# Attention projections: key tiles before query tiles, two other score banks for them, and the row-maximum products moved one place on

**Profile.** One profiled execution on the slowest core, in us unless ns is written; L12 is line 12 of the kernel. 1 busy time (PEld: TensorE's weight loads), 2 busy tenths in 40 slices (PEclk: granted clock), 3 DMA queues, 4 the chain that ended last, 5 costly groups with the idle time before them and its releaser, 6 DMA issues.

```text
span 2611.4 us, 38379 instructions
## 1 busy us (share of the span) xinstructions
PE 2560.1 (98%) x13876; PEld 1703.7 (65%) x13876; DVE 1556.2 (60%) x1911; ACT 997.6 (38%) x1185; POOL 1225.9 (47%) x621
## 2 busy tenths in 40 slices
PE   7999999999799999999999999999999999999998
PEld 6887888887565575566557555755665575557545
DVE  6454555554646755674566477556745764675565
ACT  3332233332344434443443444344434434442443
POOL 3330000000157737655575577376565755771762
PEclk8999999999899999999999999999999999999999
DMA  5431111103311050123024120501230241103001
GB/s 190 137 102 47 48 64 64 64 32 113 113 57 82 17 202 25 81 89 130 26 96 163 63 81 17 202 25 81 89 130 31 91 169 50 81 17 113 17 17 65
DMA packets 64191, 214.26 MB, mean 82 GB/s; under 512 B 9153, under 2 KB 9153, under 8 KB 63169
## 3 DMA queue, kind: packets, MB, share of 16 engines
q1 hardware_dynamic: 49504, 159.41, 16.6%
q0 software_dynamic: 14560, 52.96, 5.5%
HBM read 141.05 MB, written 71.30 MB: 81 GB/s over the span
## 4 chain that ended last, share of the span: by engine, by line
PE 94%; DVE 3%; ACT 2%; issue 1%; POOL 1%; ACTq 0%; DVEq 0%; POOLq 0%
PE psum L1403 18%; PE psum L1387 18%; PE psum L1161 17%; PE psum L1347 14%; PE psum L1180 7%; PE psum L1357 6%; PE psum L1204 4%; PE psum L1232 3%; PE psum L1417 2%; PE psum L1278 1%; ACT a_all L720 1%; PE psum L1172 1%; PE psum L1439 1%; PE psum L1292 1%; DVE r_all L773 1%
## 5 line engine op out<-in xcount | busy, mean ns | idle before, releaser
L534 POOL TENSOR_TENSOR a_all<-a_all 128x1024 f32<-128x1024 f32 x441 | 1052.5, 2387 | 578.9 <-ACT a_all L720 541.1
L988 DVE TENSOR_REDUCE small<-psum 128x2 f32<-128x1024 f32 x512 | 627.8, 1226 | 366.3 <-PE psum L1357 365.6
L720 ACT ACTIVATE a_all<-psum 128x1024 f32<-128x1024 f32 x512 | 497.2, 1023 | 507.1 <-PE psum L1387 497.4
L1387 PE MATMUL psum<-r_all 64*128 64x512 f32 x4096 | 520.8, 393 | 4.3 <-ACT a_all L720 2.9
L1403 PE MATMUL psum<-a_all 128*64 128x512 f32 x2048 | 495.7, 605 | 0.0
L1161 PE MATMUL psum<-r_all 128*128 128x512 f32 x1920 | 454.7, 395 | 6.9 <-DVE r_all L1053 5.8
L1387 PEld LDWEIGHTS psum<-r_all 64*128 64x128 f32 x4096 | 381.4, 185 | 103.5 <-ACT a_all L720 24.8
L1161 PEld LDWEIGHTS psum<-r_all 128*128 128x128 f32 x1920 | 359.8, 190 | 101.4 <-DVE r_all L860 10.2
L1347 PE MATMUL psum<-r_all 128*128 128x512 f32 x1536 | 371.2, 398 | 5.4 <-DVE r_all L1070 5.4
L1347 PEld LDWEIGHTS psum<-r_all 128*128 128x128 f32 x1536 | 284.0, 189 | 103.6 <-issue 19.3
L1403 PEld LDWEIGHTS psum<-a_all 128*64 128x64 f32 x2048 | 124.2, 136 | 235.1 <-issue 173.6
(11 more groups left out here) (128 smaller groups left out, 1752.9 us busy)
## 6 DMA issues: line engine op xcount, KB each, us to landing
r_all<-w_dram SPq DMA_DIRECT2D x48, 1024.0 KB, 5.0
xn_dram<-a_all POOLq DMA_DIRECT2D x56, 512.0 KB, 4.5
r_all<-xn_dram SPq DMA_DIRECT2D x7, 4096.0 KB, 14.7
a_all<-y_dram SPq DMA_DIRECT2D x9, 2048.0 KB, 8.3
a_all<-x SPq DMA_DIRECT2D x16, 1024.0 KB, 6.4
y_dram<-a_all SPq DMA_DIRECT2D x16, 1024.0 KB, 4.2
out<-a_all SPq DMA_DIRECT2D x32, 512.0 KB, 3.9
w_dram<-a_all POOLq DMA_DIRECT2D x16, 512.0 KB, 3.0
```

What stands on the lines that cost most here:

```text
L534: pool.tensor_tensor(p_sum[:, :, cols], probs[:, 0, :, cols] if i == 1 else p_sum[:, :, cols], probs[:, i % SLOTS, :, cols], ALU.add).then ...
L720: act.activation(probs[:, i % SLOTS, :, cols], psum[half][:, :, :], ACT.Exp, scale=SCALE).then_inc(probs_ready, 1)
L988: dve.reduce_max(max2[:, :, tile, half], psum[3][:, :, :], AX_X).then_inc(work_free, 2)
L1387: last = pe.matmul(psum[half][:, h], k[rows_], q[rows_], start=(t == 0), stop=(t == 3))
```

**Old kernel.**

| | before |
|---|---|
| median of 3 runs | 2611.92 us |
| profiled execution, its own time | 2612.87 us |
| its span | 2611.4 us |
| TensorE busy | 2560.1 us (98%) |
| VectorE busy | 1556.2 us (60%) |
| ScalarE busy | 997.6 us (38%) |
| GpSimd busy | 1225.9 us (47%) |
| share of the chain that ended last: TensorE, VectorE, ScalarE | 94%, 3%, 2% |
| mean granted TensorE clock | 0.992 |

**Reference program.**

```python
xn = _group_norm(x, gamma, beta)                 # 8 x 512 x 1024
qkv = einsum('oc,bcl->bol', w_qkv, xn) + b_qkv
q, k, v = split(qkv, 3, axis=1)                  # 8 heads of 64 channels each
weight = einsum('bct,bcs->bts', q * scale, k * scale)
weight = softmax(weight, axis=-1)                # 1024 x 1024 for each head
a = einsum('bts,bcs->bct', weight, v)
hid = einsum('oc,bcl->bol', w_proj, a) + b_proj
return x + hid
```

**Change tried.**

- The projection tiles come as key half 0, key half 1, query half 0, query half 1 (before: queries, then keys). The key halves go into `psum[0][:, 1]` and `psum[2][:, 0]`, with semaphores of their own; the query halves go through the work banks. Before, the first three went through the work banks and the fourth into `psum[2][:, 0]`.
- The 16 maximum products shift by one place: the first came before the first scores and comes behind them; the last came before the last weighing and comes behind it.
- ScalarE's copy of the sums and its high parts of `hid` come one or two tiles later, the sums on TensorE too; VectorE turns to the maxima first in every pair. The waits of the weight loads are on the last high part, and so one eviction later.

```diff
@@ -211,11 +211,12 @@
         y_loaded = [sem("y_loaded0"), sem("y_loaded12"), sem("y_loaded3")]
+        k_full = [sem("k_full0"), sem("k_full1")]
+        k_free = [sem("k_free0"), sem("k_free1")]
         v_first_full, v_first_done = sem("v_first_full"), sem("v_first_done")
         turn_full, turn_read = sem("turn_full"), sem("turn_read")
-        fourth_full, fourth_free = sem("fourth_full"), sem("fourth_free")
         next_norm_ready = sem("next_norm_ready")
@@ -255,21 +256,27 @@
+        def k_bank(half):
+            return psum[2 * half][:, 1 - half]
-        WORK0 = QK + 2 * MAXES
-        NEXT = QK - 1 + 2 * MAXES
+        Q_OF, K_OF = 0, 1
+        QK_ORDER = ((K_OF, 0), (K_OF, 1), (Q_OF, 0), (Q_OF, 1))
+        WORK0 = QK - NH + 2 * MAXES
+        NEXT = QK - NH + 2 * MAXES
         WORK = PAIRS * NEXT + NT + CT * NH
-            return b * PAIRS + p + 1
+            return (b * PAIRS + p + 2) * QK
@@ -667,7 +674,7 @@
             for i in range(QK):
-                qk_hi(0, 0, i)
+                qk_hi(0, 0, i, 0)
             for i in range(NT):
@@ -682,12 +689,12 @@
                         if more:
-                            qk_hi((p + 1) % PAIRS, par, i, pairs + 1 if i == QK - 1 else None)
-                        if p >= 2 and i == 0:
+                            qk_hi((p + 1) % PAIRS, par, i, pairs + 1)
+                        if p and i == 2:
+                            copy_sums(b, p - 1)
+                        if p >= 2 and i == 2:
                             for h in range(NH):
                                 hid_hi(b, p - 2, h)
-                        if p and i == 1:
-                            copy_sums(b, p - 1)
                     for i in range(NT):
@@ -969,16 +976,16 @@
-            def qk_lo(pair, par, i, count, fourth=False):
-                ps = psum[2][:, 0] if fourth else work.next()[1]
-                of_k, cols = i // 2, slice(i % 2 * HALF, (i % 2 + 1) * HALF)
-                to = (q_hl, k_hl)[of_k]
-                dve.wait_ge(qk_hi_done, count + i + 1)
+            def qk_lo(pair, par, i, made):
+                of, half = QK_ORDER[i]
+                ps = k_bank(half) if of == K_OF else work.next()[1]
+                to, cols = (q_hl, k_hl)[of], slice(half * HALF, (half + 1) * HALF)
+                dve.wait_ge(qk_hi_done, made * QK + i + 1)
                 dve.scalar_tensor_tensor(out=to[:, par, LO, cols], in0=ps,
-                                         scalar=bqkv_c[:, of_k * CT + pair:of_k * CT + pair + 1],
+                                         scalar=bqkv_c[:, of * CT + pair:of * CT + pair + 1],
                                          in1=f(to[:, par, HI, cols]), op0=ALU.add,
-                                         op1=ALU.subtract).then_inc(fourth_free if fourth else work_free, 1)
+                                         op1=ALU.subtract).then_inc(k_free[half] if of == K_OF else work_free, 1)
@@ -1082,21 +1089,19 @@
                     def next_qk(i):
                         if more:
-                            qk_lo((p + 1) % PAIRS, par, i, (pairs + 1) * QK, i == QK - 1)
-                    if p:
-                        next_qk(0)
+                            qk_lo((p + 1) % PAIRS, par, i, pairs + 1)
                     max_rows(pairs)
-                    if not p:
-                        next_qk(0)
+                    next_qk(0)
                     if p >= 2:
                         for h in range(NH):
                             normalise(b, p - 2, h)
                     next_qk(1)
+                    next_qk(2)
                     if p >= 2:
                         for h in range(NH):
                             hid_lo(b, p - 2, h)
-                    next_qk(2)
+                    next_qk(3)
                     if p == 0 and stage:
@@ -1108,8 +1113,6 @@
                             max_tile(m)
-                            if m == 0:
-                                next_qk(QK - 1)
                             if p and m % 2:
@@ -1338,15 +1341,16 @@
-            def qk_tile(slot, i, before=lambda j: None, fourth=False):
-                piece, cols = i // 2, slice(i % 2 * HALF, (i % 2 + 1) * HALF)
-                to = psum[2][:, 0] if fourth else next_tile()
+            def qk_tile(slot, i, before=lambda j: None):
+                of, half = QK_ORDER[i]
+                cols = slice(half * HALF, (half + 1) * HALF)
+                to = k_bank(half) if of == K_OF else next_tile()
                 for j in range(CT):
                     for k, (w, m) in enumerate(THREE):
-                        last = pe.matmul(to, w_s[:, slot, piece, w, j], xn[:, m, j, cols], start=(j == 0 and k == 0),
+                        last = pe.matmul(to, w_s[:, slot, of, w, j], xn[:, m, j, cols], start=(j == 0 and k == 0),
                                          stop=(j == CT - 1 and k == 2))
-                last.then_inc(fourth_full if fourth else work_full, 1)
+                last.then_inc(k_full[half] if of == K_OF else work_full, 1)
@@ -1366,7 +1370,7 @@
                                       for j in range(CT) for w, m in THREE]).then_inc(work_full, 1)
-            def scores(pairs, par, i):
+            def scores(pairs, par, i, more):
                 keys = slice(i * P, (i + 1) * P)
                 for half in range(NH):
@@ -1375,6 +1379,9 @@
                         pe.wait_ge(turn_read, pairs + 1)
+                        if more:
+                            pe.wait_ge(k_free[0], pairs + 2)
                     if i == 0 and half == 1:
@@ -1397,7 +1404,7 @@
-                            pe.wait_ge(fourth_free, pairs + 1)
+                            pe.wait_ge(k_free[1], pairs + 2)
                     for h in range(2):
@@ -1423,17 +1430,17 @@
             pe.wait_ge(ws_loaded[1], 16)
             for i in range(QK):
-                if i < NH:
-                    qk_tile(1, i, lambda j: pe.wait_ge(xn_lo_done, i * CT + j + 1))
-                else:
-                    qk_tile(1, i)
+                half = QK_ORDER[i][1]
+                qk_tile(1, i, lambda j: pe.wait_ge(xn_lo_done, half * CT + j + 1))
             pe.wait_ge(wv1_loaded, 16)
             rows_made = 0
                 if i >= CT:
                     pe.wait_ge(v_first_done, i - CT + 1)
+                elif i == 1:
+                    pe.wait_ge(k_free[0], 1)
                 for j in range(CT):
                     for k, (w, m) in enumerate(THREE):
@@ -1463,10 +1470,10 @@
                                     pe.wait_ge(xn_loaded, (b + 1) * 16)
-                            if i == QK - 1:
+                            if i == 1:
                                 pe.wait_ge(o_ready, ONE + pairs)
-                            qk_tile(p % 2, i, fourth=i == QK - 1)
+                            qk_tile(p % 2, i)
@@ -1474,9 +1481,9 @@
                         made[0] += 1
                         if more:
-                            if m % NT == 0:
-                                pe.wait_ge(qk_hi_done, (pairs + 1) * QK + QK - (1 if m == 0 else 0))
+                            if m == 0:
+                                pe.wait_ge(qk_hi_done, (pairs + 2) * QK)
                             max_tile(1 - par, m)
@@ -1485,18 +1492,18 @@
                         next_qk(0)
                     next_qk(1)
+                    next_qk(2)
                     if p:
                         sums(pairs - 1)
-                    for i in range(2, QK):
-                        next_qk(i)
-                    next_max()
+                    next_qk(3)
                     for i in range(NT):
-                        scores(pairs, par, i)
+                        scores(pairs, par, i, more)
                         next_max()
                         if i:
                             next_max()
                     weigh(b, p, NT - 1, more)
+                    next_max()
                     assert made[0] == MAXES
                 if last:
                     sums(b * PAIRS + PAIRS - 1, True)
```

More of the change, by code:

```diff
@@ L407, in _ @@
             load_y(1, True)
-            sp.wait_ge(work_full, QK)
+            sp.wait_ge(qk_hi_done, QK)
             load_stream(1, 4)
             def batch1(b, last, stage):
-                sp.wait_ge(fourth_full, qk_used(b, 0))
+                sp.wait_ge(qk_hi_done, qk_used(b, 0))
                 load_stream(0, 6)
-                sp.wait_ge(fourth_full, qk_used(b, 1))
+                sp.wait_ge(qk_hi_done, qk_used(b, 1))
                 load_stream(1, 10 if last else 0)
@@ L418, in batch1 @@
                     load_y(b + 2)
-                sp.wait_ge(fourth_full, qk_used(b, 2))
+                sp.wait_ge(qk_hi_done, qk_used(b, 2))
                 load_stream(0, 8)
@@ L425, in batch1 @@
                     sp.dma_start(f(xn), f(xn_dram[b + 1])).then_inc(xn_loaded, 16)
-                    sp.wait_ge(fourth_full, qk_used(b, 3))
+                    sp.wait_ge(qk_hi_done, qk_used(b, 3))
                     load_stream(1, 10)
```

(10 more changed lines are left out.)

**Predicted.** TensorE, busy 98% of the span, was taken to bound the kernel; 2611.9 + 10.6 (waits at image ends) + 0.5 (allowance between pairs) gave 2623.0 us, slower, range 2618.5 to 2629.

**Outcome.** Slower: a run takes 0.76% more time than it did.

The changed kernel takes 2631.49 us, the median of four runs (2631.25 to 2633.73), against 2612.15 us for the kernel before in four runs beside it. The ratio is 1.0076 with a 95% interval of 1.0059 to 1.0094: slower by 19.3 us, where 11.1 us had been forecast.

What follows compares the result with a forecast made beforehand.

Steps and rivals of the forecast that it cites:

- a wait for a bank at the end of each image: Value tile starts 1.94 us behind the last maximum product instead of 0.43: 1.51 us in seven of eight images, 10.6 us.
- the signal: At an image's end, between the reduction's end and the value tile's start: 0.1 us.
- the allowance for the boundary between pairs of heads: Between pairs, turning of the maxima and first maximum product both just fit; 0.5 us allowed in all.
- the strongest way to a faster kernel: Projections straight to scores, weighing over a product to projections: 0.35 us less in 31 pairs, giving 2612 us; within 0.2%: 0.12.
- the last image: Left out of the wait at image ends, since it makes no maxima at its end.
- The order of the keys and the idle bank: Projection tiles: saving put at nothing, since TensorE waited for neither bank before.

**Why the prediction was wrong.**

The main cause of the loss was foreseen, and is shown: a wait for a bank at the end of each image. The changed kernel puts the last maximum product directly ahead of the first value tile of the next image, which needs the bank that this product has just filled. TensorE waits for VectorE's reduction seven times for 1.4 us. With the first two value tiles in other, free banks, and nothing else altered, the kernel took 2621.65 us in place of 2631.49: 9.8 us of the 19.3. The prediction had put this at 10.6 us, by 1.51 us a time; the trace has 1.46 (1.89 against 0.43 from the product to the tile), since the signal that it had put at 0.1 us took 0.05.

The step that failed is the allowance for the boundary between pairs of heads. The prediction checked two things there, that the maxima are joined before TensorE turns them and that the last query tile is split before the first maximum product needs it, and wrote: "Both just fit; I allow 0.5 us in all". Both did fit. The turning of the maxima never waits there, and the first maximum product finds its banks read with 0.4 us to spare (1553.07 against 1553.45). But the allowance counted only waits, and a boundary got 0.20 us longer without one: the first scores, straight behind a projection tile, take 1.96 us where they took 1.86, and the last maximum product takes 0.43 us behind the last weighing where the first one had taken 0.33 between projections and scores. Over 31 pairs that is 6.2 us; 0.1 us of it comes back in each of the seven stretches over an image's end (91.96 against 91.88 us once the wait is gone), which leaves about 5.5, where 0.5 had been allowed. The prediction named this very passage, from projections straight to scores and from the weighing over a product to projections, as the strongest way to a faster kernel, by 0.35 us a pair; the sign came out the other way.

The cause that the runs point to is one more change of the shape of the weights on TensorE in each pair. Before, a boundary ran 128x64 (last weighing), 128x128 (projections), 128x64 (sums), 128x128, 64x128 (product and scores): four changes. After, a product stands behind the last weighing: 128x64, 64x128 (product), 128x128, 128x64, 128x128, 64x128 (scores): five. Splitting the sums into two halves, with the same products and only two more changes of shape, made a pair 0.33 us longer, 0.17 us a change, and the kernel took 2638.49 us in place of 2631.49. That is 0.17 of the 0.20 us; the few hundredths left are open. Leaving out one product of a pair gives the same price another way: without one between two weighings, where it brings two changes, a pair took 0.59 us less, and without one between projections and scores, where it brings none, 0.24 us less. The 0.24 is also what two such matmuls take in a row of sixteen (1.86 us), so to interrupt a row without a change of shape costs next to nothing. With the products moved but the old order and banks kept, the scores straight behind the projections took the same 1.96 us, and so they did in the old order with only fifteen products, all of them behind the first scores. So the key tiles have no part in it.

The trace also shows what goes with a change. These are the weight loads (PEld) around the first scores: the scores' and the next product's in the kernel after, then the scores' in the kernel before.

```profile
1551.49 1.69 PEld L1394 LDWEIGHTS psum<-r_all 64*128 64x128 f32 x16 [0.36 <-issue]
1553.22 0.19 PEld L1361 LDWEIGHTS psum<-r_all 64*128 64x128 f32 x2
```

```profile
1542.87 1.81 PEld L1387 LDWEIGHTS psum<-r_all 64*128 64x128 f32 x16
```

In the kernel after the scores follow weights of 128x128, and their first load starts at 1551.49, together with their first matmul and not ahead of it. The load of the product behind them, of the same shape, starts at 1553.22, 0.23 us ahead of its matmul at 1553.45. In the kernel before, where the scores stood behind a product of the same shape, their load too went 0.23 us ahead (1542.87 against 1543.10). The Trainium skill says on its page "TensorEngine Tiling (Array Packing)", section "Key Properties", that changing the tiling mode drains TensorE; the trace agrees in kind, with 0.17 us a change here. The Trainium skill's page "TensorE: Matmul & The Clock Gate", section "The mechanism", says that a load is pulled ahead of running matmuls where it goes to rows of the array that don't conflict with theirs, or to the background weight buffer; the load at 1553.22, ahead of its matmul, agrees with that.

A second omission is the last image. The forecast left it out, since it makes no maxima for a pair to come. But its third pair makes those of its fourth, and there no projection tile follows that could hide the reduction, the reciprocal and the join: the turning waited 2.30 us in place of 0.43. It cost little in the end. The next sums, which wait for GpSimd's additions, waited 1.79 us in place of 4.34, and the stretch behind the last turning got 2.2 us shorter.

A third part was in no sum: a pause of VectorE in the first pair of the seventh image. Its reduction starts 3.71 us late with no releaser that the profile names, and TensorE waits 2.15 us for it (VectorE, then TensorE, kernel after):

```profile
2184.34 1.23 DVE L995 TENSOR_REDUCE small<-psum 128x2 f32<-128x1024 f32 x1 [3.71 <-issue]
```

```profile
2185.62 0.69 PE L1361 MATMUL psum<-r_all 64*128 64x512 f32 x2 [2.15 <-DVE small L995]
2186.11 3.43 PE L1394 MATMUL psum<-r_all 64*128 64x512 f32 x16
```

The pause is no accident of one run. With the value tiles' banks changed too it was 3.72 us, with the sums split in halves 3.69, and TensorE waited 2.15 us each time. With the shift alone it was 1.78 us, with 0.47 us of waiting, and in the kernel before TensorE waited 0.15 us at that place. VectorE's loop over images ends ahead of the seventh, where its body stands once more as straight code, and there the profile's DMA queue named "instruction" (q14) moved a packet: at 2182.5 in the kernel after, within the pause. The reduction started 1.8 us behind that packet, as it did in the kernel before (packet at 2168.2, reduction at 2170.06), and the queue had moved none since 949 in the kernel after. So a load of VectorE's code fits, but no run took it away, and the cause stays open.

The pair took 3.6 us more than before, but the pause is only part of that. With the same wait of 2.15 us the pair took 2.07 us more with the value tiles' banks changed, and 2.04 with the sums split. What is left, 1.5 us, is TensorE's clock. In the kernel after it stood at its upper level of 2.4 GHz (granted share 1.00 from 2181.0 to 2183.5), TensorE then stood still for 2.15 us, and behind that the granted share was 0.54, almost all of it at the lower level of 1.2 GHz (stretch, length, TensorE busy, granted share, and two DMA figures):

```profile
2185.60:2189.30 3.70, 3.68 (x18) 0.54 0.00 0
```

The scores there took 3.26 us (2186.11 to 2189.37), where with the sums split, at a granted share of 1.00 behind the same wait, they took 1.85. So after the same wait the clock fell in one of three traces. The 1.8 us ahead of the first turning, where nothing was changed, goes with the clock too. Over the seven profiled kernels that turning came between 715.8 and 719.0 us, and the two latest, the kernel after (718.35) and fifteen products behind the scores (718.95), are the two that have one more stretch of phase one at the lower level (138 to 144 us, and 29 to 32). Nothing that the change touches runs at those times.

The order of the keys and the idle bank were put at nothing, and by themselves they gained nothing. But with the products moved they are needed: with the move alone the kernel took 2662.12 us, as a query tile then waited 1.4 us for its bank at 23 boundaries.

The sum, then, of the 19.3 us: 9.8 for the bank, by the medians with and without it; about 5.5 for the changes of shape; and about 1.9 for VectorE's pause (2.07 and 2.04 us in the two traces in which the clock held, less the 0.20 of the pair). That makes 17.2. The 2.1 left are of the size of what the clock does from run to run, and weren't measured apart.

**What to carry to other kernels.**

When an operation is moved from one place to another at equal work, price both places by their neighbours, not by the operation's own step: in this kernel its cost was its own time plus that of the changes of weight shape that it added, 0.24 us and 0.17 us each, and an average or a busy share shows neither. Before a last item of a stage is moved back, follow its buffer over every end of the stage, into the next image and into the last one: a gap that one follower fills (the key tile with a bank of its own) is open where another follows (the value tile in the same bank). When a kernel is bound by one engine at 98%, the start-to-start time of a marker that comes once in each pass shows 0.2 us, where totals don't. It also shows which single pass was long; look at the granted clock there before the whole of it is put down to a wait.

**What the runs showed of the hardware.**

A maximum product of two matmuls cost 0.24 us where it brought no change of the weights' shape and 0.59 us where it brought two; its own step was 0.43 us where it brought one. Two changes in the sums cost 0.33 us. A weight load started 0.23 us ahead of its matmul behind a product of the same shape, and together with it behind weights of another shape. VectorE paused 3.7 us with no releaser in the first pair behind its loop over images, in three of three kernels with the key tiles first, with a packet on an instruction queue within the pause. Behind the wait of 2.15 us that this gave TensorE, the granted clock fell from 1.00 to 0.54 over 3.7 us in one of these three traces and stayed at 1.00 in two.
